# The global net's products summed over input blocks on VectorE, with TensorE summing over partitions only

**Trace summary.** How to read it: one execution, slowest core, us unless ns; L and a number is a source line. 1 busy time by engine, 2 the same in 40 slices (tenths; PEclk the granted TensorE clock), 3 DMA queues, 4 the chain that set the end, 5 groups by cost and what they waited for, 6 DMA issues and landing times.

```text
span 2161.1 us, 38506 instructions; the slowest of 8 cores (2155.4 to 2161.1 us)
## 1 busy us (share of the span) xinstructions
PE 2125.3 (98%) x13940; PEld 1135.6 (53%) x13940; DVE 1321.7 (61%) x1538; ACT 992.2 (46%) x1572; POOL 36.9 (2%) x19
## 2 busy tenths in 40 slices
PE   6999999999999999999999999999999999999999
PEld 3544566878786868686864333333333333333444
DVE  5410544444444444445355999999999999998322
ACT  3511114434343434334345665666666666665211
POOL 2300000000000000000000000000000000000000
PEclk9999899999999999999999999999999999999999
DMA  8241310000001000000121020101010102000222
GB/s 254 74 166 59 100 38 30 26 25 25 28 14 30 21 30 11 30 21 20 57 91 50 20 78 12 59 1 59 1 59 1 59 1 79 1 1 1 98 98 98
DMA packets 72839, 104.25 MB, mean 48 GB/s; under 512 B 3792, under 2 KB 54096, under 8 KB 70608
## 3 DMA queue, kind: packets, MB, share of 16 engines
q1 hardware_dynamic: 72656, 101.80, 14.9%
HBM read 68.24 MB, written 33.55 MB: 47 GB/s over the span
## 4 chain that ended last, share of the span: by engine, by line
PE 95%; DVE 2%; issue 1%; ACT 1%; DMA 0%; SPq 0%; DVEq 0%; ACTq 0%
PE accp L673 10%; PE denp L673 10%; PE sc L656 6%; PE sc L490 5%; PE sc L492 5%; PE sc L491 5%; PE sc L658 5%; PE sc L660 5%; PE sc L524 4%; PE sc L525 4%; PE sc L526 4%; PE sc L726 3%; PE sc L730 3%; PE sc L728 3%; PE sc L595 2%; PE sc L596 2%
## 5 line engine op out<-in xcount | busy, mean ns | idle before, releaser
L1371 ACT ACTIVATE slotC<-sc 128x1024 f32<-128x1024 f32 x256 | 250.7, 1025 | 148.6 <-PE sc L661 136.2
L940 DVE TENSOR_TENSOR slotB<-slotB 128x512 f16<-128x512 f32 x168 | 115.8, 689 | 236.6 <-ACT slotB L1280 236.0
L1118 DVE TENSOR_TENSOR slotA<-slotA,slotC 128x1024 f32<-128x1024 f32 x192 | 235.0, 1224 | 22.5 <-ACT slotC L1371 6.6
L656 PE MATMUL sc<-slotC 64*128 64x512 f16 x512 | 195.1, 381 | 1.3 <-ACT slotC L1371 0.8
L490 PE MATMUL sc<-slotA,slotB 128*128 128x512 f16 x512 | 195.3, 382 | 0.7 <-DVE slotB L933 0.7
L491 PE MATMUL sc<-slotA,slotB 128*128 128x512 f16 x512 | 195.1, 381 | 0.0
L492 PE MATMUL sc<-slotA,slotB 128*128 128x512 f16 x512 | 195.1, 381 | 0.0
L657 PE MATMUL sc<-slotC 64*128 64x512 f16 x512 | 195.1, 381 | 0.0
L659 PE MATMUL sc<-slotC 64*128 64x512 f16 x512 | 193.2, 377 | 0.0
L658 PE MATMUL sc<-slotC 64*128 64x512 f16 x512 | 193.2, 377 | 0.0
L661 PE MATMUL sc<-slotC 64*128 64x512 f16 x512 | 193.1, 377 | 0.0
(11 more groups left out here) (246 smaller groups left out, 5309.4 us busy)
## 6 DMA issues: line engine op xcount, KB each, us to landing
qk_d<-slotB SPq DMA_DIRECT2D x64, 256.0 KB, 2.7
slotC<-qk_d SPq DMA_DIRECT2D x16, 1024.0 KB, 8.7
slotB<-x SPq DMA_DIRECT2D x16, 512.0 KB, 8.4
v_d<-slotB SPq DMA_DIRECT2D x32, 256.0 KB, 2.0
slotC<-v_d SPq DMA_DIRECT2D x8, 1024.0 KB, 12.6
slotA<-x SPq DMA_DIRECT2D x16, 512.0 KB, 4.2
out<-slotA SPq DMA_DIRECT2D x15, 512.0 KB, 2.9
slotB<-w SPq DMA_DIRECT2D x9, 512.0 KB, 6.7
```

The source lines that it names most:

```text
L656: pe.matmul(b[:, 0:512], k[0:64, kh], q[0:64, qh], start=True, stop=False)
L1118: dve.tensor_tensor(part, part, sig[i % RING], ALU.add).then_inc(asum_done, 1)
L1371: act.activation(sig[i % RING], ps[i % 3][:, :], AF.Sigmoid, scale=0.125).then_inc(sig_done, 1)
```

**Timings so far.**

| what | value |
|---|---|
| time, median of 3 runs | 2162.08 us (2160.02 to 2162.57) |
| the profiled execution's own time | 2162.75 us |
| its span (slowest core) | 2161.1 us |
| spans of the 8 cores | 2155.4 to 2161.1 us |
| PE busy, share of the span | 2125.3 us, 98% |
| DVE busy | 1321.7 us, 61% |
| ACT busy | 992.2 us, 46% |
| chain that ended last | PE 95%, DVE 2%, issue 1%, ACT 1% |
| granted TensorE clock, mean of that core | 0.994 |

**Reference program.**

```python
xn = layernorm(x)                                  # per sequence 2048 x 1024
g = xn.mean(axis=1, keepdims=True)                 # 1 x 1024
h = gelu(g @ gc_w1 + gc_b1)                        # 1024 -> 512
h = gelu(h @ gc_w2 + gc_b2)                        # 512 -> 256
gf = sigmoid(h @ gc_w3 + gc_b3)                    # 256 -> 1
out = xn
for _ in range(3):
    tf = coupling_net(out)                         # 1024 -> 1024 -> 512 -> 256 -> 1
    coupling = 0.1 + adaptive_range * (0.7 * gf + 0.3 * tf - 0.5) * 2.0
    out = out + coupling * twist(out)
result = x + attention(xn) + out                   # 16 heads, sigmoid weights
```

**Modification.** The first two layers of the global net formed each block of 128 outputs by accumulating matmuls over the input blocks, 8 and 4 of them, with the weights as the stationary operand and one column moving. Now VectorE multiplies each input block's weights by that block's inputs, one scalar per partition, and adds the blocks up in `gsum`; TensorE multiplies each 128 columns of `gsum` by a column of ones. The first layer's sums stand on VectorE behind low half 5, the second layer's behind low half 9.

```diff
+        gsum_done = sem("gsum_done")
...
+        gsum = co[:, 1024:1536]
...
             queries_keys(0, 16)
-            pe.wait_ge(gact_done, 1)
-            pe.wait_ge(gw_in, 16)
+            pe.wait_ge(gsum_done, 8)
             pe.wait_ge(va_done, 2 * NTT)
             for oc in range(4):
-                for kc in range(8):
-                    mm = pe.matmul(bank[7][:, oc:oc + 1],
-                                   gw1_sb[:, kc * 512 + oc * 128: kc * 512 + (oc + 1) * 128],
-                                   gcin[:, kc:kc + 1], start=(kc == 0), stop=(kc == 7))
+                mm = pe.matmul(bank[7][:, oc:oc + 1], gsum[:, oc * 128:(oc + 1) * 128], one,
+                               start=True, stop=True)
             mm.then_inc(gmm_done, 1)
             queries_keys(16, 24)
-            pe.wait_ge(gact_done, 5)
-            pe.wait_ge(gw2_in, 16)
+            pe.wait_ge(gact_done, 1)
+            pe.wait_ge(gsum_done, 12)
             for oc in range(2):
-                for kc in range(4):
-                    mm = pe.matmul(bank[6][:, oc:oc + 1],
-                                   gw2_sb[:, kc * 256 + oc * 128: kc * 256 + (oc + 1) * 128],
-                                   gch1[:, kc:kc + 1], start=(kc == 0), stop=(kc == 3))
+                mm = pe.matmul(bank[6][:, oc:oc + 1], gsum[:, oc * 128:(oc + 1) * 128], one,
+                               start=True, stop=True)
             mm.then_inc(gmm_done, 1)
...
+            def global_sums(w, v, nk, n, base):
+
+                for kc in range(nk):
+                    if kc == 0:
+                        dve.tensor_scalar(gsum[:, 0:n], w[:, 0:n], v[:, 0:1], None,
+                                          ALU.mult).then_inc(gsum_done, 1)
+                    else:
+                        dve.wait_ge(gsum_done, base + kc)
+                        dve.scalar_tensor_tensor(gsum[:, 0:n], w[:, kc * n:(kc + 1) * n], v[:, kc:kc + 1],
+                                                 gsum[:, 0:n], ALU.mult, ALU.add).then_inc(gsum_done, 1)
...
                 if g in (1, 4, 8, 11):
                     combine((1, 4, 8, 11).index(g))
+                if g == 5:
+                    dve.wait_ge(gact_done, 1)
+                    dve.wait_ge(gw_in, 16)
+                    global_sums(gw1_sb, gcin, 8, 512, 0)
                 if g == 7:
                     net_tables()
+                if g == 9:
+                    dve.wait_ge(gact_done, 5)
+                    dve.wait_ge(gw2_in, 16)
+                    dve.wait_ge(gmm_done, 2)
+                    global_sums(gw2_sb, gch1, 4, 256, 8)
             late_weights()
```

**Outcome.** About level: a run takes 0.19% less time than it did.

| | before | changed |
|---|---|---|
| median of 22 runs each | 2162.42 us | 2158.20 us |
| ratio, 95% interval | | 0.9981 [0.9974, 0.9988] |
| the profiled execution's own time | 2162.75 us | 2157.66 us |
| its span (slowest core) | 2161.1 us | 2156.0 us |
| spans of the 8 cores | 2155.4 to 2161.1 us | 2151.4 to 2156.0 us |

The kernel is faster by 0.19%, about 4.2 us. On the slowest cores TensorE's busy time fell by 11.4 us and VectorE's rose by 7.4 us, so more than half of what TensorE was relieved of did not reach the time. The places are few.

What follows compares the result with a forecast made beforehand. TensorE was taken to bound the stage; after waiting for VectorE's sums and running eight matmuls it resumes near 252.0 instead of 257.9, so 2162.1 - 5.9 = 2156.2 us, range 2152.7 to 2159.3.

Steps and rivals of the forecast that it cites:

- within 0.2%: Whole kernel: the outcome that its time changes by at most 0.2%, chance 0.23; faster had 0.72, slower 0.05.
- TensorE bounds the stage, and the first layer's one-column matmuls hold it: Global net's first layer: 64 one-column matmuls hold TensorE for 11.15 us, from 246.74 to 257.9, between query and key projections.
- VectorE is late, the sums end near 250.4, and TensorE waits about 3.7 us for them, with 0.2 us for the hand-over: First layer's sums, behind low half 5: run from about 244.1 to 250.4; TensorE, done at 246.74, waits some 3.7 us.
- The eight remaining matmuls take 1.4 us: Global net's first layer on TensorE: 8 of 64 matmuls remain and take an eighth of 11.15 us, 1.4 us.
- The pause leaves the clock low and the half-clock stretch stays: Projections behind the first layer: TensorE's pause leaves the clock at its lower level, so the half-clock stretch stays.
- The second layer's saving does not count: Coupling net's first layer waits for the last weight combination and low half, so cutting 16 second-layer matmuls to 4 saves nothing.
- The 5.9 us last to the end, since TensorE is busy throughout later: Behind the first layer: TensorE resumes near 252.0 instead of 257.9 and, being busy later, keeps 5.9 us to the end.
- its strongest way to be slower: VectorE's sums: at 1.4 us each the first set ends near 255.5, the second delays the last combination; 2164 us.
- the clock hold through the pause: TensorE's pause ahead of the first layer: should the clock hold, some 3.5 us more are gained, to 2152.7 us.

**Why the prediction was right in direction and range, and its saving 1.7 us too large.**

The forecast was 2156.2 us, 5.9 us less than before; the change took 2158.2 us, 4.2 us less by the medians. That is 0.19%, so of the three outcomes that were given chances the middle one came, "within 0.2%" at 0.23, by a hair; the interval of the ratio, [0.9974, 0.9988], reaches to both sides of that line.

The main cause of the outcome: the cut is worth about 11 us, and TensorE gave more than half of it back because VectorE reached the sums too late. Of this 4.2 us, as a mean over the cores, are the pause itself, and about 2.6 us are the half clock behind it: the first layer's eight matmuls took 1.6 us where they take 0.95 us at full clock, and on average 9 projections behind them stood 0.43 us apart instead of 0.22. On a second chip, with the matmuls cut and no sums to wait for, the mean span of cores 0 to 3 fell from 2163.3 to 2152.4 us; with the same sums placed two low halves earlier in VectorE's queue, where it had idled, it fell to 2153.5 us (ratio to the kernel before 0.9931 [0.9911, 0.9952]); with the first layer's sums where the change puts them, and the second layer left on TensorE, only to 2160.1 us (0.9979 [0.9954, 1.0003]). The whole change was run on the first chip alone, with 0.9981 [0.9974, 0.9988].

- *TensorE bounds the stage, and the first layer's one-column matmuls hold it.* Right: with the matmuls cut and no sums the kernel was 10.9 us faster on cores 0 to 3 of the second chip.
- *VectorE is late, the sums end near 250.4, and TensorE waits about 3.7 us for them, with 0.2 us for the hand-over.* Right in kind, and a little short: TensorE's pause was 4.2 us as a mean over the cores, against 3.9, and 4.97 us on the slowest core. That the sums ended there at 250.41 is luck in part: they took 6.5 us instead of 6.2 and began 0.2 us earlier. The three cores with shorter pauses, 2.9 to 3.2 us, are those where VectorE could take low half 4 at 230.5 to 231.8 instead of 233.1 to 233.8. That low half waits for ScalarE's copy, which on the slowest core was released by the store of an earlier group.
- *The eight remaining matmuls take 1.4 us.* The mean was 1.6 us: 1.8 us on five cores, 1.0 on two and 1.4 on one. The 11.15 us taken out were those of one core; the mean of the eight was 10.6. Removed were thus 9.0 us, not 9.75.
- *The pause leaves the clock low and the half-clock stretch stays.* Right: 6 to 13 projection matmuls ran at half speed behind the first layer, after 9 to 14 before. With the sums placed earlier there was no pause and not one such matmul.
- *The second layer's saving does not count, because the coupling net's first layer waits for VectorE's last low half.* Right: from the start of the second layer to that start 10.8 us pass on every core before, and 10.8 us on seven of eight cores after. The 1.34 us that the second layer is shorter (0.50 instead of 1.84 us) went into the wait for that low half, which grew from 0.5 to 0.9 us to 1.85 to 2.65 us. With the second layer back on TensorE this wait was at most 0.94 us; with the matmuls cut and no sums it was 2.25 to 3.87 us.
- *The 5.9 us last to the end, since TensorE is busy throughout later.* Too large, in two places. By the items above the gain at the first layer was about 4.7 us as a mean, and not 5.9; with a half-speed stretch two projections shorter behind it the whole stage, from the mean's matmuls to the start of the coupling net's first layer, became 5.1 us shorter (85.63 to 80.56 us). Of that about 1.1 us was lost again at the start of the coupling net's first layer, where the forecast expected no loss: 18 to 27 of its first matmuls ran at half speed on every core, and before, four cores had none. The mean is 22.5 instead of 11.6, and each costs some 0.1 us (0.21 instead of 0.11 us to the next). 5.1 - 1.1 = 4.0 us, close to the 4.2 measured.

On four cores of the kernel before, that layer kept full speed; this is the timeline of TensorE on one of them, core 5:

```profile
288.71 0.58 PE L570 MATMUL denp<-small,slotB 128*128 128x1 f32 x4 [2.25 <-ACT small L1300]
290.20 0.27 PE L524 MATMUL sc<-slotB,slotC 128*128 128x256 f16 x1 [0.91 <-DVE slotB L819]
290.31 0.27 PE L525 MATMUL sc<-slotB,slotC 128*128 128x256 f16 x1
```

Here the waits are 2.25 and 0.91 us, and the matmuls stand 0.11 us apart. Whether the loss of 1.1 us belongs to the longer wait is open, and the other runs speak for a part of it at most. On the second chip, in the two runs with the second layer on TensorE, the wait was at most 0.94 us, and yet 15 of the 16 cores ran 15 to 25 matmuls there at half speed, most of them after a start at full speed. The first 51 matmuls took 7.1 us from first start to last start as a mean of those runs, and 7.6 us in the two with the second layer cut, so about 0.5 us goes with the cut there, where the first chip shows 1.1 us (6.65 to 7.78 us) in one execution of each kernel.

What the forecast named as its strongest way to be slower did not come: a scaled sum was feared to take 1.4 us, and a step of the chain took 0.86 us. That VectorE's added work eats the gain is refuted too: the same sums added to the kernel before, with TensorE unchanged, gave 0.9998 [0.9979, 1.0017]. Nor did the clock hold through the pause, by which the forecast would have come to 2152.7 us.

**What to carry to other kernels.**

When work moves to an engine with spare time, look at where in that engine's queue it will stand, and not only at the engine's share of busy time: here VectorE was busy 61% of the span, and yet the sums came 3 to 5 us late, with inputs that were there at 229 us already, as the kernel with the sums placed earlier showed on one core. Put the moved work into an idle gap that the trace shows ahead of its reader. And price what the relieved engine then runs into: here the pause cost 4.2 us, and the half clock behind it another 2.6 us.

**What the runs showed of the hardware that had not been expected.**

- A scaled sum with one scalar per partition took 0.75 us for 128x512, where a sum of two tensors of that size takes 0.69 us, and in a dependent chain they stood 0.86 us apart (5.90 us for seven: six steps and one length), where the forecast took 0.79. The Trainium skill, page "VectorE: DVE Perf Modes", section on the TRN2 errata, gives 691 ns for the plain sum of 512 elements, with which the 0.69 agrees; for the scaled sum it has no figure.
- The length of the half-speed stretch differs between cores that run the same program: 6 to 13 matmuls behind the first layer, at 0.43 us each. On two cores the eight one-column matmuls still ran at full speed after a pause of 2.9 us (1.0 us for all), and so did the first projections behind them, one on the one core and five on the other; the next eight ran at half speed. The Trainium skill, page "TensorE: Matmul & The Clock Gate", Part 1, says that the number of slow matmuls at a kernel's start varies between runs of one kernel and should not be fitted. What these traces show is a spread of the same kind, between the cores of one execution and in the middle of the kernel; each kernel has the trace of one execution, so none here shows a spread between runs.
